# Turning a group's sums back one quarter later, joined to the turning of x_i

### Which function is being tuned?

```python
x_i = x[tgt]                                  # 25000 edges, 256 features, tgt sorted
x_j = x[src]
feat = jnp.concatenate([x_i, x_j - x_i], axis=-1)
h = jax.nn.relu(feat @ W1 + b1)               # 512 -> 512
msg = h @ W2 + b2                             # 512 -> 256
out = jax.ops.segment_sum(msg, tgt, num_segments=num_nodes)
deg = jax.ops.segment_sum(jnp.ones(...), tgt, num_segments=num_nodes)
x = _layernorm(x + out / (deg + 1e-08), axis=-1)   # 50000 rows
```

### Which lines change?

`turn_back`, `rows_before_norm` and `edge_stats` of a group move from the end of the step after it into quarter 0 of the step after that. On TensorE the eight transposes then stand right behind the eight of `turn_x` for x_i; on VectorE the row updates and statistics stand behind the first `split_x` of the step. The square root and the scale of the group move from quarter 1 to quarter 2. The last two groups keep the old places.

```diff
@@ ScalarE, step
-                    if c == 1 and live(u - 2):
+                    if c == (2 if u - 2 < LAST - 1 else 1) and live(u - 2):
                         edge_root(u - 2, par)
@@ TensorE, step
                     if live(u + 1) and c % 2 == 0:
                         turn_x(u + 1, 1 - par, c)
                         turn_x(u + 1, 1 - par, c + 1)
+                    if c == 0 and live(u - 2) and u - 2 < LAST - 1:
+                        turn_back(u - 2, par, 0)
+                        turn_back(u - 2, par, 1)
...
-                    if c == 3 and live(u - 1):
+                    if c == 3 and live(u - 1) and u - 1 >= LAST - 1:
                         turn_back(u - 1, 1 - par, 0)
                         turn_back(u - 1, 1 - par, 1)
@@ VectorE, step
                         split_x(u + 1, 1 - par, c)
+                    if c == 0 and live(u - 2) and u - 2 < LAST - 1:
+                        rows_before_norm(u - 2, par, 0)
+                        rows_before_norm(u - 2, par, 1)
+                        edge_stats(u - 2, par)
...
-                    if c == 1 and live(u - 2):
+                    if c == (2 if u - 2 < LAST - 1 else 1) and live(u - 2):
                         edge_scale(u - 2, par)
...
-                if live(u - 1):
+                if live(u - 1) and u - 1 >= LAST - 1:
                     rows_before_norm(u - 1, 1 - par, 0)
                     rows_before_norm(u - 1, 1 - par, 1)
                     edge_stats(u - 1, 1 - par)
```

### What did one profiled run look like?

One profiled execution on the slowest core, in us unless ns is written; L12 is line 12 of the kernel. 1 busy time (PEld: TensorE's weight loads), 2 busy tenths in 40 slices (PEclk: granted clock), 3 DMA queues, 4 the chain that ended last, 5 costly groups with the idle time before them and its releaser, 6 DMA issues.

```text
span 999.8 us, 14153 instructions
## 1 busy us (share of the span) xinstructions
PE 944.1 (94%) x4715; PEld 791.3 (79%) x4715; DVE 719.8 (72%) x1339; ACT 629.3 (63%) x1235; POOL 703.0 (70%) x711
## 2 busy tenths in 40 slices
PE   2599999999999999999999999999999999999991
PEld 1478888888888888878888888888888888888891
DVE  5669999989989999866566566666656656656553
ACT  3777787787777777765555555555555555555662
POOL 6557666666666666557777777777777777777764
PEclk9799999999999999999999999999999999999996
DMA  7999889989989989822222323332333333333321
GB/s 234 310 315 312 307 302 316 314 308 309 321 303 312 318 305 315 294 75 73 80 76 82 95 85 88 98 95 90 96 98 95 96 102 94 95 104 100 94 85 52
DMA packets 65557, 181.04 MB, mean 181 GB/s; under 512 B 14245, under 2 KB 22074, under 8 KB 65484
## 3 DMA queue, kind: packets, MB, share of 16 engines
q1 hardware_dynamic: 35416, 108.99, 30.5%
q0 software_dynamic: 28224, 69.34, 23.4%
q10 hardware_dynamic: 1844, 1.81, 0.6%
HBM read 110.91 MB, written 76.94 MB: 188 GB/s over the span
## 4 chain that ended last, share of the span: by engine, by line
PE 86%; DMA 3%; ACT 3%; DVE 2%; issue 2%; POOL 2%; POOLq 0%; ACTq 0%; DVEq 0%
PE l L559 17%; PE l L555 17%; PE l L557 17%; PE turn L545 8%; PE l L571 8%; PE l L569 8%; PE l L570 8%; PE l L587 4%; DMA xj<-in_x_dram,take 1%; POOL out_dram L352 1%; ACT node L425 1%; DMA xi<-in_x_dram,take 1%; ACT l L445 1%; DVE n_stats L659 1%; DMA node<-in_x_dram 1%
## 5 line engine op out<-in xcount | busy, mean ns | idle before, releaser
L555 PE MATMUL l<-xt_hi,w_hi 128*128 128x512 f32 (+1 forms) x784 | 315.3, 402 | 0.0
L559 PE MATMUL l<-xt_hi,w_lo 128*128 128x512 f32 (+1 forms) x784 | 307.2, 392 | 0.0
L557 PE MATMUL l<-xt_lo,w_hi 128*128 128x512 f32 (+1 forms) x784 | 306.3, 391 | 0.0
L444 ACT ACTIVATE h_hi<-l,b_col 128x512 fp32r<-128x512 f32 x196 | 134.3, 685 | 255.5 <-PE l L559 255.0
L737 DVE TENSOR_TENSOR h_lo<-l,h_hi 128x512 fp32r<-128x512 f32 x196 | 135.3, 690 | 182.5 <-ACT l L445 182.5
L352 POOL DMA_INDIRECT out_dram<-hold,put x196 | 202.6, 1033 | 64.0 <-issue 57.3
L345 POOL DMA_INDIRECT xj<-in_x_dram,take x196 | 208.1, 1061 | 53.8 <-issue 45.2
L345 POOL DMA_INDIRECT xi<-in_x_dram,take x196 | 191.5, 977 | 76.6 <-issue 43.7
L425 ACT ACTIVATE node<-node,n_shift,n_rstd 128x256 f32<-128x256 f32 x294 | 155.2, 594 | 46.9 <-DVE n_shift L673 46.9
L678 DVE TENSOR_TENSOR xt_lo<-turn,xt_hi 128x512 fp32r<-128x512 f32 x196 | 133.4, 681 | 57.4 <-ACT xt_hi L439 57.0
L559 PEld LDWEIGHTS l<-xt_hi,w_lo 128*128 128x128 f32 x784 | 148.1, 189 | 31.4
(11 more groups left out here) (76 smaller groups left out, 873.8 us busy)
## 6 DMA issues: line engine op xcount, KB each, us to landing
node<-in_x_dram SPq DMA_DIRECT2D x97, 512.0 KB, 6.3
out_dram<-node SPq DMA_DIRECT2D x97, 512.0 KB, 5.0
same<-same_dram SPq DMA_DIRECT2D x49, 128.0 KB, 3.3
xi<-in_x_dram,take POOLq DMA_INDIRECT x196, 3.0
xj<-in_x_dram,take POOLq DMA_INDIRECT x196, 3.7
out_dram<-hold,put POOLq DMA_INDIRECT x196, 2.4
hold<-in_L_gnn_W_dram ACTq DMA_DIRECT2D x1, 1024.0 KB, 11.6
hold<-in_L_gnn_W_dram ACTq DMA_DIRECT2D x1, 512.0 KB, 15.0
```

What stands on the lines that cost most here:

```text
L555: nc.tensor.matmul(l1[:, c % 2, cut], w1_hi[:, k, cols], xt_hi[:, par, k, cut], start=(k == 0), stop=False)
L557: nc.tensor.matmul(l1[:, c % 2, cut], w1_hi[:, k, cols], xt_lo[:, par, k, cut], start=False, stop=False)
L559: last = nc.tensor.matmul(l1[:, c % 2, cut], w1_lo[:, k, cols], xt_hi[:, par, k, cut], start=False, stop=(k == KC - 1))
```

### What were the times without the change?

| what | before |
|---|---|
| time, median of 3 (range) | 1003.05 us (1001.48 to 1004.5) |
| profiled execution: time, span | 1001.66 us, 999.8 us |
| busy share of the span: PE, DVE, ACT, POOL | 94%, 72%, 63%, 70% |
| chain that ended last | PE 86% |
| 60 to 420 us (fill): PE, DVE, ACT busy | 360.00, 324.01, 279.41 us of 360 |
| 480 to 960 us (scatter): PE, DVE, ACT busy | 477.50, 299.47, 263.42 us of 480 |
| granted TensorE clock in both stretches | 1.00 |

### Faster or slower?

Change in run time: +0.32%.

| | kernel before | changed kernel |
|---|---|---|
| median of 14 runs each, us | 1002.92 (1001.48 to 1004.50) | 1005.95 (1004.05 to 1008.91) |
| ratio, 95% interval | | 1.0032 (1.0025 to 1.0040) |
| profiled execution: time, span, us | 1001.66, 999.8 | 1006.00, 1004.2 |

The changed kernel is about 3 us slower, 0.3%.

The account below looks back on a forecast made before the run. The prediction took TensorE to bound the kernel where the change acts. Its one saving, about 1.2 us from 46 joined bursts, with no other gain or loss in the central case, led to 1001.9 us, range 998 to 1004.5 us.

Parts of the forecast that it names:

- TensorE bounds the kernel in both stages: TensorE was taken as busy for all of 360 us in the fill and 477.50 of 480 us in the scatter stage.
- The border between matmuls and transposes: On TensorE, joining two bursts of eight transposes into one of sixteen saves one border per step, about 0.025 us.
- the 1.2 us of the sum: Total saving forecast on TensorE from 46 joined bursts, about 1.2 us or 0.12% of the time.
- VectorE only swaps its order: At the step's head, x_i's first split comes before the row updates; the following split of h stays where it was.
- the sums themselves give no wait: No TensorE wait on the sums to be saved: turning back waited for them only 3.4 us in all.
- a late split of h in the scatter stage: Head-of-step VectorE work delays h's first split; layer 1's third quarter waits some 0.2 us in 27 steps, giving about 1008 us.
- the prediction had it stay: On VectorE, the split of h following x_i's first split stays where it was, since later transposes are long done.

### Why was the prediction wrong?

The main cause of the measured outcome: the eight transposes that turn the sums back stood on TensorE between layer 1 of quarter 3 and the next x_i burst (the eight transposes that turn x_i), and by that gave ScalarE and VectorE 0.89 us more for the chain that ends in the fourth split of x (VectorE's making of the lo part from the last of a group's four turned blocks of x). Without them, TensorE comes to the second half of the x_i burst some 0.58 us before that split is done, in every step that follows one with five node blocks. The burst is cut in two and about 0.64 us are lost, in nine steps of the fill, 5.8 us, and a tenth burst is cut at the border of the stages; with the border the fill became 6.3 us longer. With the sums turned back later on TensorE and nothing else changed, the kernel took 1006.39 us against 1003.59 of the kernel before beside it, with the same ten cut bursts. That is the run that shows it. With TensorE's old place put back and the rest left changed, those waits were gone, but the time was not: 1006.00 us against 1003.07, for a second cost that is told below.

Point by point:

- That TensorE bounds the kernel in both stages was right; the losses here are time that TensorE lost between its instructions, and the gain is in the main such time that it got back.
- The border between matmuls and transposes was priced at 0.025 us. Steps without a wait went from 19.02 to 19.01 us in the fill, and from 19.02 to 19.04 down to 19.01 late in the scatter stage: 0.01 to 0.03 us, over 46 steps less than the 1.2 us of the sum. The sign was right, and this is not what made the prediction miss.
- The step that failed: the prediction said that VectorE only swaps its order, and took from it that nothing behind waits longer; it put TensorE's new waits at nothing. It looked at what comes after the moved transposes, not at what had been using the time that they took in their old place. Those waits cost 0.64 us in each long step of the fill. The slack was in the trace: the fourth split ended 0.32 us ahead of its use in the kernel before, less than the 0.89 us that were moved away.
- That the sums themselves give no wait was right: 3.4 us before, 3.0 after, at the end of the kernel. The last two groups kept their order, as it said.
- The way to a slower end that the prediction named, a late split of h in the scatter stage, did not happen. That stage became 2.3 us shorter. The gain was missed as well: four waits for gathered x_j rows, each in a step of about 19.8 to 19.9 us, are gone, though the first eleven steps of the stage are still 2.0 us longer in all than 19.01 each, two of them by waits for gathered x_i rows. With the change in the scatter stage alone the kernel took 1000.62 us (ratio 0.9981, 0.9967 to 0.9996); with the change in the fill alone, 1009.15 us.

VectorE's part is not free either. With the row updates, the statistics and the scale moved and the sums turned back in the old place, the kernel took 1006.00 us against 1003.07: the fill became 2.4 us longer, by long steps of 19.24 us, and the scatter stage 1.0. In those long steps the second split of x ends 9.60 us after the start of the x_i burst instead of 9.28, and the second half of the x_j burst is due at 9.50. The split of h ahead of it starts 0.32 us later too (6.69 instead of 6.37), where the prediction had it stay. In the full change this does not show as a wait, because the double burst at the head of the step brings x_j later: in one such step its second half is due 0.57 us after the split's end (166.28 and 165.71). So the losses of the two parts do not add up. Where the 0.32 us come from was read from the two traces and not tried by itself: the scale in quarter 2 puts the block statistics behind it 0.30 us and the last relu 0.16 us later, and the first split, now ahead of the row updates, has to wait for ScalarE's hi part.

The Trainium skill, "Perfetto Trace Analysis", section "Optimizing Scalar/DVE Operations", speaks of ScalarE and VectorE causing bubbles on other engines without being saturated. The trace agrees: VectorE was busy for 320.12 of 360 us, 89%, in the stretch where TensorE waited for it.

### What carries over to other kernels?

Work on the engine that bounds a kernel is also cover for the chains of the others. Before such work is moved, measure from the event that starts a chain to the use that ends it, on both sides, in the step with the most work and not in the mean step; the move is free only if the slack is larger than what leaves the stretch. And where a kernel has two stages with different neighbours, try a new order in each by itself: here the fill lost 6.3 us and the scatter stage gained 2.3, and the change in the scatter stage alone was the faster kernel, 1000.62 us against 1003.07.

### What did the runs show of the hardware?

A DMA issue of GpSimd that starts while VectorE adds the residual (two SBUF operands of 128x1024) takes up to twice as long. From the timelines of GpSimd and VectorE of the kernel before:

```profile
884.66 1.02 POOL L352 DMA_INDIRECT out_dram<-hold,put  x1 [0.30 <-issue]
885.99 1.94 POOL L352 DMA_INDIRECT out_dram<-hold,put  x1 [0.30 <-issue]
```

```profile
885.83 1.21 DVE L731 TENSOR_TENSOR hold<-xi,b_row 128x1024 f32<-128x1024 f32 x1
```

Between 440 and 930 us all 25 issues longer than 1.3 us start during this add, and together they are 20.0 us over 1.0 each. They start 0.15 to 0.71 us into it, and all of them end 0.84 to 0.88 us after it has ended. The eight issues that were under way when an add began, one of them by only 0.08 us, took 0.97 to 1.01 us. In the changed kernel there are 20 such issues, 16.7 us over, and also 20 with the turning back alone moved on TensorE; with it put back in its old place and all else as changed there are 25. GpSimd has 8 gathers at a spacing of 1.29 us and on average 6.1 scatters at 1.33 in a step, 18.4 of 19.02 us, so one stall of 0.9 us is more than a step leaves free. This fits the lost and regained waits for x_j, but no run moved the add by itself, so the link from the stalls to those waits is argued and not shown. The Trainium skill, "SBUF — State Buffer", section "Who interferes with whom", has VectorE and GpSimd share one pair of ports under an exclusive lock; the trace agrees in that the issue at 885.99 took 1.94 us under the add and its neighbour 1.02, and in that the long issues end at one distance from the add's end, wherever in it they began; which port they wait for, no run here shows.
